# Attention scores from two fp32r parts on 64-row groups, with paired maxima of 128x1024 and row-wise loads

### What is the reference?

```python
# first attention ("kind 0"): x is (4, 512, 128); keys and values are the queries
q = jnp.einsum('bse,oe->bso', x, wq) + bq
qh = q.reshape(HEADS, b, s, hd);  kh = vh = qh          # hd = 8, HEADS = 16
attn = jax.nn.softmax(jnp.einsum('hbqd,hbkd->hbqk', qh, kh) / math.sqrt(emb), axis=-1)
out = jnp.einsum('hbqk,hbkd->hbqd', attn, vh).reshape(b, s, emb)
# last attention ("kind 3"): q, k, v of their own, four key blocks of 128
s_blk = jnp.einsum('bhqd,bhkd->bhqk', q, k_blk) * scale
m = jnp.max(s_blk, axis=-1, keepdims=True)              # maximum within each key block
e = jnp.exp(s_blk - m)
num = num + jnp.einsum('bhqk,bhkd->bhqd', e, v_blk);  den = den + jnp.sum(e, -1, keepdims=True)
```

### Which lines change?

Each query and key is kept as two fp32r parts (high, and what is left) in place of three bf16 parts. One head needs 32 rows: 8 of indicators and negated maxima, 24 of part products. Two heads b share 64 rows of one tile, the keys of the other head being zero there, so the 128 rows hold all four heads. Pass a issues two matmuls of 64 rows, one on the upper and one on the lower half of the rows, into two adjacent banks, and one reduction reads both as 128x1024. Pass b issues one matmul of 64 rows at a time, alternating between the halves, with two banks. The negated maxima of all four heads are added to the queries in one bank by fp32r identity matmuls, and one 128x512 copy replaces four small ones. The loads from scratch are whole rows of up to 2048 fp32; GpSimd copies each head group from them into fp32r tiles (`put`), and also splits the maxima (`split`), which VectorE did. VectorE's reordering of the keys is gone. Pass a runs 13 pairs ahead. Weights fetched ahead are placed from the top of SBUF.

```diff
-            AHEAD = 15
+            AHEAD = 13
 # PE
-                        e.matmul(p, l[:, qt * 128:(qt + 1) * 128], r, start=True, stop=True).then_inc(*at_a.tick(n, t, u, j))
+                def stage_a(k):
+                    t, j, h = k // 8, k % 8 // 2, k % 2
+                    q.wait_ge(*kk_put.at(n, t))
+                    if k >= 2:
+                        q.wait_ge(*at_max.at(n, k - 2))
+                    for z in range(2):
+                        r = slice(64 * z, 64 * z + 64)
+                        a = e.matmul(bank[2 * (k % 2) + z], QQ[t % 3][r, j * 128:(j + 1) * 128], KK[t % 4][h][r], start=True, stop=True)
+                    a.then_inc(*at_a.tick(n, k))
+                def put(t):
+                    p = claim_m(q, ("place", t))
+                    q.wait_ge(*at_split.at(n, t))
+                    e.matmul(p, identr, QQ[t % 3], start=True, stop=False, skip_group_check=True)
+                    for j in range(4):
+                        s = slice(j * 128, (j + 1) * 128)
+                        a = e.matmul(p[:, s], pt[t % 2][:, s], identr, start=False, stop=(j == 3), skip_group_check=True)
+                    a.then_inc(*at_place.tick(n, t))
+                def stage_b(i):
+                    t, j, b = i // 16, i % 16 // 4, turn_of[i % 4]      # turn_of = (0, 2, 1, 3)
+                    r = slice(b // 2 * 64, b // 2 * 64 + 64)
+                    q.wait_ge(*at_qb.at(n, t))
+                    if i >= 2:
+                        q.wait_ge(*at_e.at(n, i - 2))
+                    e.matmul(bank[4 + i % 2], KK[t % 4][b % 2][r, j * 128:(j + 1) * 128], QB[t % 2][r], start=True, stop=True).then_inc(*at_b.tick(n, i))
 # ACT: one copy for all four heads, in place of one for each
-                    e.copy(queries(pieces[(t // 4) % 2][0][96:K], t, b), i_).then_inc(*at_mrow.tick(n, t, b))
+                    e.copy(QB[t % 2], bank[7]).then_inc(*at_qb.tick(n, t))
 # DVE
-                        e.tensor_reduce(mxa[t % 3][:, o:o + nkb], bank[place_a["a", t, u, j]].rearrange("p (k n) -> p k n", k=nkb), X,
-                                        ALU.max).then_inc(*at_max.tick(n, t, u, j))
+                    e.tensor_reduce(o, wide[k % 2].rearrange("p (z k n) -> p z k n", z=2, k=nkb), X, ALU.max).then_inc(*at_max.tick(n, k))
-                    e.tensor_copy(pieces[i % 2][1][0:96, :].rearrange("p (g c t) -> p g c t", g=16, c=16)[:, 4 * lo:4 * hi, :, :],
-                                  src[0:96, :].rearrange("p (c g t) -> p g c t", g=16, c=16)[:, 4 * lo:4 * hi, :, :]).then_inc(*k_set.tick(n, i, key))
 # POOL (splits the maxima of t, then fetches t + 2 out of the loaded rows)
+                    e.tensor_copy(columns(QQ[t % 3]), head(QS[g], t)).then_inc(*qq_put.tick(n, t))
+                    for z in range(2):
+                        a = e.tensor_copy(columns(KK[t % 4][z]), head(KS[g][z], t))
+                    a.then_inc(*kk_put.tick(n, t))
 # SP: for each group of four t, lo to hi of its 512-column pieces
+                    for b in range(4):
+                        r, z = 32 * b + 8, KS[c % 2][b % 2]
+                        e.dma_start(QS[c % 2][r:r + 16, to], scratch[0, :, b, :, cols]).then_inc(*done.land(n))
+                        e.dma_start(QS[c % 2][r + 16:r + 24, to], scratch[0, 0, b, :, cols]).then_inc(*done.land(n))
+                        e.dma_start(z[r:r + 8, to], scratch[side, 0, b, :, cols]).then_inc(*done.land(n))
+                        e.dma_start(z[r + 8:r + 24, to], scratch[side, :, b, :, cols]).then_inc(*done.land(n))
```

More of the change, by code:

```diff
@@ L112, in build @@
         cb = sb("cb", [128, CONST_B.shape[1]], BF16)
+        identr, selr = (sb(n, [128, 128], F32R)[:, :] for n in ("identr", "selr"))
         st = sb("st", [128, NT, 6])
@@ L116, in build @@
         lg_sb = sb("lg", [128, 128])
-        mem = {"n": 0, "used": [], "tensors": {}}
+        mem = {"n": 0, "used": [], "high": False}
         def take(name, n, dt=F32):
             size = -(-n * (2 if dt == BF16 else 4) // 64) * 64
[L121 to L125, removed]
+            if mem["high"]:
+                a = nc.sbuf_top // 64 * 64 - size
+                for lo, hi in sorted(mem["used"], reverse=True):
+                    if a < hi and a + size > lo:
+                        a = lo - size
+            else:
+                a = nc.sbuf_base
+                for lo, hi in sorted(mem["used"]):
+                    if a < hi and a + size > lo:
+                        a = hi
+            assert nc.sbuf_base <= a and a + size <= nc.sbuf_top, (name, n, a, size, nc.sbuf_top)
             mem["n"] += 1
@@ L1913, in pre_attention @@
                 return Pre(sp, (wq, wk, wv, wo, bcol, bub, None))
-            ebuf = take("e", 8192)
-            rem, parts, full = split_buffers(ebuf, 0, 1792)
+            first = fine("p", 512)
             def sp(q):
@@ L1947, in late @@
-            def late(q):
[L1948 to L1952, removed]
+                q.e.activation(first[0], bank[7], ACT.Identity, bias=bcol, scale=1.0).then_inc(*qk_hi.tick(m, 0))
+            def dve(q):
+                q.wait_ge(*qk_hi.at(m, 0))
+                q.e.scalar_tensor_tensor(first[1], bank[7], bcol, first[0].bitcast(F32), ALU.add, ALU.subtract).then_inc(*qk_lo.tick(m, 0))
@@ new lines, in late, with store_sequences @@
+            def late(q):
+                for z, ready in enumerate((qk_hi, qk_lo)):
+                    q.wait_ge(*ready.at(m, 0))
+                    store_sequences(q, m, 0, z, first[z])
+            return Pre(sp, (wq, wk, wv, wo, bcol, bub, first), pe=pe, act=act, dve=dve, late=late)
+        scratch = ins["scratch"]
+        def store_sequences(q, n, c, z, p):
+            for b in range(4):
+                o = scratch[0, z, b].rearrange("d (g c n) -> g c d n", g=4, c=16)[c]
+                q.e.dma_start(o, p[:, b * 128:(b + 1) * 128].bitcast(F32)).then_inc(*scr_in[c].land(n))
@@ L1954, in attention, with store_heads @@
+        def store_heads(q, n, g, c, side, z, p):
+            o = scratch[side, z, c].rearrange("d (g h n) -> g h d n", g=4, h=4)[g]
+            q.e.dma_start(o, p[32 * g:32 * g + 32, :].bitcast(F32)).then_inc(*scr_in[g if z else 4 + g].land(n))
         def attention(kind, n, pre, prepare):
@@ L1996, in attention, with ahead @@
[L1996 to L1999, removed]
+            def ahead(k):
+                if k < 128:
+                    order.append(("a", k, 0))
+                    if k % 8 == 7:
+                        order.append(("split", k // 8, 0))
             if kind == 0:
                 order.append(("values", 0, 0))
[L2002 to L2018, removed]
-                    order.append(("values", t + 1, 0))
@@ L2020, in attention @@
-            order += [("o", 15, 2), ("o", 15, 3)]
-            uses_p = [("proj", i) for i, k in proj if k == 0] + ([("v", t) for t in range(NT)] if kind == 3 else [])
-            uses_a, uses_m = [], []
-            for s, i, u in order:
[L2025 to L2030, removed]
+            for k in range(AHEAD):
+                ahead(k)
+                if k == AHEAD - 2:
+                    order.append(("place", 0, 0))
@@ new lines, in attention @@
+            for i in range(256):
+                t, s = i // 16, i % 16
+                if i % 2 == 0:
+                    ahead(i // 2 + AHEAD)
+                order.append(("b", i, 0))
+                if i % 4 == 2 and i >= 6:
+                    j = (i - 6) // 4
+                    order.append(("av", j // 4, j % 4))
+                if s == 8 and t + 1 < 16 and kind == 0:
+                    order.append(("values", t + 1, 0))
+                if s == 11 and t + 1 < 16:
+                    order.append(("place", t + 1, 0))
+                if kind == 0 and t >= 4:
+                    if (t % 4, s) in ((0, 14), (1, 2), (1, 5), (1, 6)):
+                        order.append(({14: "turn", 2: "out", 5: "add", 6: "finish"}[s], t // 4 - 1, 0))
@@ L2031, in attention @@
+            order += [("av", 15, 3)]
+            uses_p = [("proj", i) for i in todo] + ([("v", t) for t in range(NT)] if kind == 3 else [])
+            uses_m = []
+            for s, i, u in order:
+                if s in ("place", "values", "out", "turn"):
+                    uses_m += [(s, i)]
                 elif s == "finish" and i >= 2:
-                    uses_m += [("feat", i - 2, 0)]
+                    uses_m += [("feat", i - 2)]
             place_p, before_p = turns(uses_p, 4)
-            place_a, before_a = turns(uses_a, 3)
@@ L2035, in attention, with head @@
             before_m = turns(uses_m, 1)[1]
-            b_bank = lambda t, u, j: bank[3 + (16 * t + 2 * u + j) % 3]
-            b_before = lambda t, u, j: (16 * t + 2 * u + j - 3) // 2
-            def queries(z, t, b):
+            def head(z, t):
                 if kind == 0:
[L2041 to L2044, removed]
-            def keys(z, t, b):
-                o = ((t % 4) * 4 + b) * 512
-                return z[:, o:o + 512]
```

(162 more changed lines are left out.)

355 lines of the change are left out of this document (118 added, 237 removed).

### Where does the old version spend its time?

How to read it: one execution, slowest core, us unless ns; L and a number is a source line. 1 busy time by engine, 2 the same in 40 slices (tenths; PEclk the granted TensorE clock), 3 DMA queues, 4 the chain that set the end, 5 groups by cost and what they waited for, 6 DMA issues and landing times.

```text
span 2120.0 us, 26356 instructions
## 1 busy us (share of the span) xinstructions
PE 1678.2 (79%) x9632; PEld 1145.3 (54%) x9632; DVE 1325.4 (63%) x3122; ACT 953.1 (45%) x1668; POOL 323.6 (15%) x313
## 2 busy tenths in 40 slices
PE   3699579999479979937995997599596389997494
PEld 2487413333258768715873885388496222223494
DVE  5565368885556453485337576757586378884584
ACT  1233238778123345324435422542174348885273
POOL 3200000000410000020003223322402200001302
PEclk9999759999579989977998988897698669999697
DMA  4020363200111200010001000000354453200373
GB/s 132 14 74 24 62 97 46 32 14 1 54 34 61 70 5 1 1 56 14 1 1 36 1 1 14 27 1 1 102 169 119 118 74 45 46 1 1 102 210 98
DMA packets 116359, 103.88 MB, mean 49 GB/s; under 512 B 17968, under 2 KB 102032, under 8 KB 115984
## 3 DMA queue, kind: packets, MB, share of 16 engines
q1 hardware_dynamic: 114182, 98.00, 19.5%
q0 software_dynamic: 2048, 4.20, 0.6%
HBM read 88.41 MB, written 13.76 MB: 48 GB/s over the span
## 4 chain that ended last, share of the span: by engine, by line
PE 62%; DVE 21%; ACT 5%; issue 4%; DMA 3%; POOL 2%; SPq 2%; another core or an unknown queue 1%; POOLq 1%; DVEq 0%; ACTq 0%
PE bank L91 11%; PE bank L93 10%; PE bank L92 10%; PE bank L423 5%; PE bank L2129 5%; PE bank L2144 5%; PE bank L2101 4%; DVE mx L2313 4%; PE bank L170 2%; DVE xn L198 2%; PE bank L2108 2%; PE bank L450 1%; POOL yg L1829 1%; PE bank L748 1%
## 5 line engine op out<-in xcount | busy, mean ns | idle before, releaser
L2313 DVE TENSOR_REDUCE mx<-bank 128x1 f32<-128x512 f32 (+1 forms) x512 | 323.5, 680 | 75.0 <-PE bank L2101 72.2
L2245 ACT ACTIVATE e<-bank 128x512 f32<-128x512 f32 x512 | 276.7, 596 | 64.8 <-PE bank L2129 62.0
L2129 PE MATMUL bank<-qq,kk 99*128 99x512 bf16 (+1 forms) x512 | 161.3, 395 | 2.2 <-ACT e L2245 1.8
L587 DVE TENSOR_TENSOR hid<-hid,bank 128x512 f32<-128x512 f32 x96 | 65.9, 686 | 100.7 <-ACT hid L489 100.7
L828 DVE TENSOR_TENSOR hl<-q,hh 128x512 fp32r<-128x512 f32 x64 | 44.3, 692 | 130.1 <-ACT hh L798 108.1
L91 PE MATMUL bank<-wdh,midh 128*128 128x256 f32 (+1 forms) x384 | 119.6, 311 | 6.5 <-DVE x L1328 5.2
L190 POOL TENSOR_SCALAR rs<-mv 128x4 f32<-128x4 f32 x52 | 12.7, 245 | 728.9 <-DVE mv L184 728.5
L170 PE MATMUL bank<-cf,xn 128*128 128x128 f32 x192 | 42.4, 361 | 96.3 <-DVE xn L198 83.8
L92 PE MATMUL bank<-wdl,midh 128*128 128x256 f32 (+1 forms) x384 | 114.5, 298 | 0.0
L93 PE MATMUL bank<-wdh,midl 128*128 128x256 f32 (+1 forms) x384 | 114.3, 298 | 0.0
L2101 PE MATMUL bank<-qq,kk 72*128 72x512 bf16 x256 | 88.2, 420 | 31.7 <-DMA qq<-scratch 19.7
(11 more groups left out here) (352 smaller groups left out, 4297.7 us busy)
## 6 DMA issues: line engine op xcount, KB each, us to landing
w<-in_L_ffn_W SPq DMA_DIRECT2D x30, 512.0 KB
w<-in_L_ffn_w_kernel SPq DMA_DIRECT2D x32, 344.0 KB
w<-in_L_ffn_W SPq DMA_DIRECT2D x30, 256.0 KB
qq<-scratch SPq DMA_DIRECT2D x18, 384.0 KB
wo<-in_L_ffn_wo_kernel SPq DMA_DIRECT2D x16, 320.0 KB
scratch<-e SPq DMA_DIRECT2D x36, 128.0 KB, 2.4
w<-in_L_ffn_W SPq DMA_DIRECT2D x30, 128.0 KB
sorted_y<-y SPq DMA_DIRECT2D x30, 128.0 KB, 1.8
```

The lines of the kernel that those rows point to most:

```text
L587: e.tensor_tensor(h, h, up_bank(i, f)[1][0:fn, :], ALU.mult).then_inc(*hid_set.tick(n, i, f))
L2129: e.matmul(b_bank(t, u, j), keys(kk[0:K], t, b)[:, k * 128:(k + 1) * 128], queries(qq[0:K], t, b), start=True, stop=True).then_inc(*at_b.t ...
L2245: e.activation(er[u][:, j * 512:(j + 1) * 512], b_bank(t, u, j), ACT.Exp, bias=0.0, scale=scale).then_inc(*at_e.tick(n, t, u, j))
L2313: e.tensor_reduce(mxa[t % 3][:, o:o + nkb], bank[place_a["a", t, u, j]].rearrange("p (k n) -> p k n", k=nkb), X, ALU.max).then_inc(*at_max ...
```

### How fast was the old version?

| | before |
|---|---|
| median of 3 runs | 2115.3 us |
| the profiled execution's own time | 2121.79 us |
| its span | 2120.0 us |
| TensorE busy | 1678.2 us (79%) |
| VectorE busy | 1325.4 us (63%) |
| ScalarE busy | 953.1 us (45%) |
| GpSimd busy | 323.6 us (15%) |
| 512 row maxima of 128x512 (VectorE) | 323.5 us, 680 ns each |
| 512 exponentials of 128x512 (ScalarE) | 276.7 us, 596 ns each |

### What was predicted before the run?

The prediction took TensorE to set the pace in both attentions, with all three engines nearly full after the change. Savings of 56 us in the loops and 26 us at the starts gave 2115 - 82 = 2033 us, between 1980 and 2085 us.

### Did it help?

The edit cost 1.4% of the run time.

The changed kernel takes 2145.17 us (median of 10 runs, 2138.11 to 2153.84), the kernel before on the same chip 2114.53 us: a ratio of 1.0138, 95% interval 1.0114 to 1.0163. It is slower by about 30 us. The profiled execution took 2153.87 us, so its trace shows some 9 us more than a usual run. Each ratio in this document is to runs of the kernel before on the same chip and leaves slow runs out, which were two, of 5041 and 3875 us, among the ten with three banks for pass b alone; what slowed them is not known.

What follows compares the result with a forecast made beforehand.

Steps and rivals of the forecast that it cites:

- TensorE sets the pace and loses work.: Steady part of both attentions: TensorE is the limit; pass a's halves side by side save about 2 us per head group.
- 13.0 and 12.0 us per head group, 56 us in both loops.: Loops of both attentions: head groups fall from 15.0 and about 13.5 us, saving 16 x (2.0 + 1.5) = 56 us.
- the two banks of pass b: Pass b, two banks instead of three: a value product between two of its matmuls starves ScalarE now and then; no separate size.
- Starts shorter by 13 us in each attention.: Starts of both attentions: whole-row loads need fewer pieces and no reordered-key copy, saving 13 us each, 26 us together.
- The forecast's way to the other side, 2140 us: Both attentions: serial halves, slow fp32r matmuls and GpSimd copies, pass b waiting: 16 us per head group; slower by over 1%: 0.05.

### Why was the prediction wrong?

The forecast was 2033 us, 82 us faster; measured was 30 us slower. The main cause of the loss is the start of the last attention: its split queries and keys go through DRAM in 64 stores of 32 rows, of which the 48 last take 34.68 us to issue on one queue, behind the first loads. The exponentials go into the buffers that these stores read, and the next loads stand behind the stores: ScalarE waits 18.65 us at the first exponential, which comes 25 us later after the first projection than before the change. With these 48 stores joined into 16 and nothing else changed the kernel took 1.0046 of the time before in place of 1.0138, 19 us of the 30; with the two parts of a sequence also laid side by side in the scratch, 1.0021, which is no difference; some 14 us of that run's trace are loops at the clock's lower level, 0.50, where the run with fewer stores alone had 1.00. The rest of the miss is gain that did not come: 26 us forecast at the starts, and 56 us in the two loops, which took 5 us more together.

- **TensorE sets the pace and loses work.** Right, though less than forecast. The halves of the rows run side by side: two matmuls of pass a and two of pass b took 0.73 us together, where before the change they took 1.04 us. The forecast had about 2 us less of TensorE per head group from pass a alone. By its busy share (95% to 90% in the first attention, 98% to 86% in the last) TensorE works about 1.5 us less per head group in all.
- **13.0 and 12.0 us per head group, 56 us in both loops.** Wrong; this step cost the forecast about half of what it missed. The head groups took 14.2 and 13.4 us, from 15.0 and 13.4 us. The forecast named the two banks of pass b as something that would starve ScalarE now and then, and gave it no term of its own; it happened in nearly every four exponentials, 0.82 us each time. A value product takes about 1 us of TensorE, and two banks hold two exponentials, which ScalarE works off in 1.1 us; the next score matmul has still to run after the product, 0.5 us, and ScalarE waits for it. With a third bank for pass b and single maxima, 20 us came back (1.0042), though VectorE's ring in pass a became the next limit. With that and both repairs of the transfers the kernel was 1.1% faster than before (0.9891), still far from the forecast's 3.9%.
- **Starts shorter by 13 us in each attention.** Wrong in sign: 4 us longer in the first attention and 25 us in the last. The forecast counted the loads' DMA issues and took whole rows to be quick. It did not count the last attention's stores at all, of which there are 64 in place of 24, nor that the exponentials' buffers are the ones they read. The row-wise loads were slow as well: in the first 10 us of the first attention (242 to 252 us) the DMA share was 0.24 and the rate 70 GB/s, where the kernel before had 0.63 and 121 GB/s. With the two parts of a sequence side by side in the scratch, so that a 16-row load has 16 rows outermost in place of two blocks, the share was 0.85 and the rate 115 GB/s, and the last of these loads landed 17.8 us after the first projection in place of 32.4 us. The Trainium skill, "DMA: Bandwidth & Descriptors", section "Why a DMA increments its semaphore by 16 and not by 1", says that a transfer uses the largest number of engines up to 16 that divides the slowest dimension of both sides, which would be, as an estimate, 2 of 16 for a 16-row load in two blocks. The two shares agree in direction, and the number of engines was not seen by itself.
- **That repair gave only 5 us in the first attention**, because 1 MB of indicator rows (16 loads of 64 KB), broadcast by DMA, then came last. With them issued first in the changed kernel, and the scratch left as it was, nothing was gained (1.0136), since then the row-wise loads came last. The two changes of this start were not run together.
- **The last head group.** Not foreseen. Without pass a beside them, the last 16 exponentials took 9.4 us before the change and 12.5 us after it at the full clock of 2.4 GHz, since TensorE waits for ScalarE in every round; in the last attention of the profiled execution 18.3 us, with the granted clock at 0.50 (1.2 GHz).

The forecast's way to the other side, 2140 us, had the right time by another path: it wanted 16 us per head group in both attentions, and they took 14.2 and 13.4 us. That it came within 6 us of the measured 2145 us is chance.

### What carries over to other kernels?

When work is taken off the busiest engine, ask which buffers the others hand over through. With a ring of two, ask whether what the producer puts between two hand-overs, here 1 us of value product and the next score matmul, is longer than what the consumer has left in the ring, here 1.1 us. Count a stage's stores and their issue on their queue like any other work, and look at what shares a buffer with a store's source. For transfers, read the DMA share while an engine waits: a low share beside a long wait is a reason to try the same bytes in another shape. Then look at what lands last, since here the wait passed from the repaired loads to the transfers behind them.

### What did the runs show of the hardware that was not expected?

- Weight loads of 64x128 fp32r took 191 ns (pass b), those of bf16 before the change 98 ns (pass b) and 102 ns (pass a, 72x128). They did not hold the head group where it was: with three banks for pass b, single maxima and weight loads of 190 ns it took 12.69 us in place of 13.44 us.
- A pair of fp32r matmuls on separate halves of the rows takes longer than one bf16 matmul of the same 512 columns: such pairs began 0.34 us apart at the full clock, and the bf16 matmuls before the change 0.22 us.
- TensorE's clock fell in the middle of work. After the change, at the end of the last attention, pass a has ended and TensorE waits about 0.7 us for ScalarE in each round of four exponentials; the granted clock is then 0.50 of full, 1.2 GHz, and the round takes 4.55 us in place of 3.10 us:

```profile
1939.05 0.98 PE L2112 MATMUL bank<-qb,kk 64*128 64x512 f32 x2 [0.68 <-ACT e L2198]
1939.96 1.07 PE L2122 MATMUL bank<-e,ve 128*32 128x512 f32 x8
...
1943.88 1.64 PE L2122 MATMUL bank<-e,ve 128*32 128x512 f32 x8
...
1956.04 1.28 PE L2112 MATMUL bank<-qb,kk 64*128 64x512 f32 x2 [0.69 <-ACT e L2198]
1957.25 1.93 PE L2122 MATMUL bank<-e,ve 128*32 128x512 f32 x8
```

The value product goes from 1.07 to 1.93 us. With the indicator rows issued first and nothing else changed, the same head group kept a clock of 1.00 (1930 to 1945 us), so it does not happen in every execution. Of the twelve last head groups in the six traces with two banks for pass b, four ran at half the clock and took 18.3 us; of the six in the three traces with three banks, none did, and of the two before the change, none. What decides it stays open.
